# Identity products nobody reads, in TensorE's idle stretches between the token part and the first scan

## The edit

A table names five places, as (round, step), and a number of products for each. At the head of each such step TensorE multiplies the 128x128 identity by itself that many times, into a part of a PSUM bank whose contents nobody reads. `DTX_AT[2]` is 29. 83 products are added; nothing is taken out or moved.

```diff
     TAIL_AT = (2, 5, 6, 8, 9, 9, 11, 13, 17, 22, 25, 26, 29, 29)
     SPLIT_MID = 16
+    BUSY = (((-2, 0), 24), ((-1, 0), 9), ((-1, 26), 36), ((-1, DTX_AT[2]), 6), ((-1, 30), 8))
...
+            def keep_busy(products):
+                for n in range(products):
+                    M(ps_q[:, 1, 0:P], ident[:], ident[:], start=True, stop=True)
+
             def body(b, slot):
                 for s in range(STEPS):
+                    for at, products in BUSY:
+                        if isinstance(b, int) and (b, s) == at:
+                            keep_busy(products)
                     if first(b, -2) and s == U_AT[1] + 1:
                         similarity()
```

## The computation

```python
h = _L0_tok_ref(x, ...)                       # (16, 256, 512)
h = h + _L0_attn_ref(_layernorm(h), ...)      # the Mamba block
h = h + _L0_ffn_ref(_layernorm(h), ...)

def _mamba_fwd(x, ...):
    u = x * rsqrt(mean(x * x)) * norm_w
    xc, z = split(u @ W_in.T)
    xs = silu(conv(xc) + conv_b)
    dBC = xs @ W_x.T                          # low-rank dt, B, C
    dt = softplus(dt_lr @ W_dt.T + b_dt)
    dA = exp(dt[..., None] * A)
    dBx = dt[..., None] * Bm * xs[..., None]
    h_t = dA_t * h + dBx_t; y_t = einsum(h_t, C_t)     # the scan over 256 tokens
    return (ys + xs * D) * silu(z) @ W_out.T + x
```

## Where the time went without the edit

| of the kernel before | |
|---|---|
| time, median of 3 | 3311.76 us |
| profiled execution: its time, its span | 3311.24 us, 3309.5 us |
| TensorE, VectorE, ScalarE, GpSimd busy | 90%, 85%, 71%, 59% |
| last store of the token part issued | 184.3 us |
| TensorE idle ahead of its first work of the layer stage | 20.17 us |
| TensorE idle ahead of the transpositions of `dt * x` | 10.35 us |
| first scan starts | 266.78 us |
| mean granted clock, whole kernel | 0.96 |
| granted clock, 248 to 268 us | 0.50 |

### One profiled run, no edit

How to read it: one execution, slowest core, us unless ns; L and a number is a source line. 1 busy time by engine, 2 the same in 40 slices (tenths; PEclk the granted TensorE clock), 3 DMA queues, 4 the chain that set the end, 5 groups by cost and what they waited for, 6 DMA issues and landing times. The chain is left out here.

```text
span 3309.5 us, 56015 instructions
## 1 busy us (share of the span) xinstructions
PE 2972.9 (90%) x17225; PEld 2619.4 (79%) x17225; DVE 2815.9 (85%) x3266; ACT 2357.8 (71%) x4705; POOL 1961.8 (59%) x1204
## 2 busy tenths in 40 slices
PE   1556676999999999999999999999999999799998
PEld 1545555898898989898988889898988879677776
DVE  8937788999999999998999999999999963377776
ACT  5748898979798888888797978788888730133333
POOL 0034888777676767676777777676767640033343
PEclk9777788999999999999999999999999999899999
DMA  1263554576666666675666676666667575511111
GB/s 41 64 232 123 167 169 144 208 253 222 239 223 242 226 221 246 222 257 208 254 227 239 218 260 213 234 227 227 250 216 262 201 267 190 213 53 52 52 52 59
DMA packets 231615, 634.74 MB, mean 192 GB/s; under 512 B 18465, under 2 KB 109857, under 8 KB 230689
## 3 DMA queue, kind: packets, MB, share of 16 engines
q1 hardware_dynamic: 231328, 631.25, 54.0%
HBM read 574.30 MB, written 56.89 MB: 191 GB/s over the span
## 5 line engine op out<-in xcount | busy, mean ns | idle before, releaser
L923 POOL TENSOR_TENSOR la_y<-la_y,la_z 128x1024 f32<-128x1024 f32 x512 | 1232.7, 2411 | 635.0 <-DVE la_z L1350 626.7
L1340 DVE TENSOR_TENSOR_SCAN la_ps_d<-la_da,la_ps_d 128x1024 f32<-128x1024 f32 x512 | 1171.1, 2287 | 82.6 <-PE la_ps_d L1573 53.4
L1082 ACT ACTIVATE la_da<-la_dt,la_a 128x255 f32<-128x255 f32 x2048 | 872.0, 506 | 0.8 <-DVE la_ps_d L1340 0.3
L1070 ACT ACTIVATE la_dts<-la_dtx_t,la_bc_tok 128x512 f32<-128x512 f32 x1024 | 683.8, 722 | 54.2 <-PE la_ps_d L1573 46.2
L1350 DVE TENSOR_TENSOR la_z<-la_ps_d,la_c_all 128x1024 f32<-128x1024 f32 x512 | 623.9, 1219 | 25.7 <-POOL la_y L923 6.4
L1573 PE MATMUL la_ps_d<-la_ident,la_dts 128*128 128x128 f32 x4096 | 551.3, 279 | 90.3 <-DVE la_z L1350 39.7
L1573 PEld LDWEIGHTS la_ps_d<-la_ident,la_dts 128*128 128x128 f32 x4096 | 483.3, 144 | 156.3 <-issue 78.9
L1597 PE MATMUL la_ps_p<-la_u_t,la_ring 128*128 128x256 f32 x2032 | 491.8, 390 | 24.3 <-DVE la_t L1379 17.0
L1588 PE MATMUL la_ps_q<-la_e_hi,la_x_hi 128*128 128x384 f32 x2048 | 481.3, 356 | 12.8 <-DMA la_e_lo<-wlo_scratch 7.2
L1597 PEld LDWEIGHTS la_ps_p<-la_u_t,la_ring 128*128 128x128 f32 x2032 | 386.0, 196 | 72.8 <-issue 23.4
L1588 PE MATMUL la_ps_q<-la_e_lo,la_x_hi 128*128 128x384 f32 x2048 | 443.0, 337 | 0.0
(11 more groups left out here) (267 smaller groups left out, 3390.5 us busy)
## 6 DMA issues: line engine op xcount, KB each, us to landing
la_e_hi<-whi_scratch SPq DMA_DIRECT2D x246, 768.0 KB, 4.3
la_e_lo<-wlo_scratch SPq DMA_DIRECT2D x246, 768.0 KB, 5.8
la_ring<-in_w_in SPq DMA_DIRECT2D x127, 512.0 KB, 4.6
la_c_all<-c_scratch SPq DMA_DIRECT2D x128, 256.0 KB, 5.9
la_ring<-in_w_out SPq DMA_DIRECT2D x64, 512.0 KB, 6.1
whi_scratch<-la_e_hi SPq DMA_DIRECT2D x32, 384.0 KB, 2.3
wlo_scratch<-la_e_lo SPq DMA_DIRECT2D x32, 384.0 KB, 3.3
ff_h<-h_scratch SPq DMA_DIRECT2D x17, 512.0 KB, 3.6
```

The source lines that it names most:

```text
L923: G.tensor_tensor(y[:, ch], y[:, ch], z[:, s % 2], ALU.add).then_inc(y_added, 1)
L1070: A.activation(dts[:, t % 2, j], dtx_t[:, j, half * HP:(half + 1) * HP], ACT.Copy, scale=bc_tok[:, slot, j, n:n + 1]).then_inc(dts_ready, 1)
L1082: A.activation(da[:, t % DA_SLOTS, i, 1:T], dt[:, slot, c, 1:T], ACT.Exp, scale=a_w[:, c, n:n + 1])\
L1340: V.tensor_tensor_scan(ps_d[:, s % 2], da[:, s % DA_SLOTS].rearrange("p i t -> p (i t)"), ps_d[:, s % 2], 0.0, ALU.mult, ALU.add).then_inc ...
```

## On the chip

Run time stayed within half a per cent, up by 0.22%.

The change makes the kernel slower: 3319.06 us against 3310.74 us, medians of 17 runs each, ratio 1.0022 with a 95% interval of 1.0015 to 1.003 (5.0 to 9.9 us). The forecast was 3311.5 us with 3303 to 3317 around it. The profiled execution of the new kernel took 3323.75 us, the longest of its 17 and 4.7 us above their median, so its trace holds some loss that the median doesn't have.

A forecast was written before the change was run, and what follows sets the result against it. It took a serial chain up to the first scan to bound the kernel, the scans then following one another. Earlier clock -5.0 us plus 5.5 us for the block of 36 gave about +0.5 us: 3311.5 us, range 3303 to 3317.

The forecast's parts named there:

- what the block of 36 costs: Ahead of the dt*x transpositions: 36 products behind the wait for C, starting at half clock, make them 7.0 to 9.5 us late.
- the gain of 2.4 us on the way to the first scan: From the dt*x transpositions to the first scan: at full clock the way loses 0.5, 1.0 and 0.9 us.
- the 5.0 us that the first two blocks: Before the copy of C: an earlier clock from the 24 and 9 products was to bring -5.0 us together.
- the 3.8 us forecast: Early real work, until about 211.4 us: 9 us at half clock shrink by 3.8 us, ScalarE's copies between stay.
- The 9 products were to hold the clock for the low-rank products: Before the low-rank fill at 228.28 us: the 9 products may hold the clock, its second half then saves 1.2 us.
- whatever moves the first scan moves the end: Scan part: scans follow one another with VectorE nearly full, so whatever moves the first scan at 266.78 us moves the end.
- 4.6 to 7.1 us: At the first scan: net delay from the block of 36, after the 2.4 us gained on the way there.
- The 9 us at half clock: Early real work, until about 211.4 us: the stretch at half clock, where 12 passes took what 20 took at full.
- The price of a product: Each identity product on TensorE: two passes, about 0.43 us at half clock and 0.22 us at full.
- fitting their gaps: Blocks of 6 and 8 products: they lie in gaps of 2.5 and 1.9 us that about hold them.

## Afterwards

### Why the prediction was wrong

**The main cause of the slowdown that the runs show is the block of 36 products, which TensorE's queue reaches only behind its wait for ScalarE's copy of C.** Taking the delay away gave about half of the loss back. (C is what the states of the scan are multiplied by.) The copy of C begins at 251.59 us, the block runs from 252.00 for 9.96 us, and the transpositions of `dt * x`, on which the first scan waits, start 10.22 us behind the beginning of that copy, where it was 3.07 us: 7.15 us of delay. With the same 36 products put ahead of the wait (and into another PSUM tile) the distance was 3.07 us again, and the first scan came at 265.17 us, not 270.78; with them left out, at 264.53 us. The medians were 3313.66 and 3314.19 us in place of 3319.06; held against their own runs of the kernel before, 3.6 and 3.3 us of the 7.3 us were given back, with intervals that overlap. The other 4 us or so stay in both kernels, and their cause is open.

**The ledger of the trace.** Before the copy of C: -0.91 us. The block: +7.15. From the first of those transpositions to the first scan at full clock: 8.97 us in place of 11.21, -2.24. First scan: +4.00 us. The clock that falls behind it: +2.38. Fourth scan: +6.38 us, and 6.5 and 6.1 us at the 65th and the 497th. The median time moved by 8.3 us, by the ratio 7.3 us, 5.0 to 9.9.

**Right: what the block of 36 costs.** It was forecast that it stands behind the wait for C, that the clock is at half when it starts, and that it delays the transpositions of `dt * x` by 7.0 to 9.5 us; 7.15 us were measured. So was the gain of 2.4 us on the way to the first scan (2.24).

**Wrong, the step that turned the sum: the 5.0 us that the first two blocks (24 and 9 products) were to bring by an earlier clock.** They brought nothing. From TensorE's first real work of the layer stage, the transpositions of its input, to the copy of C the kernel took 50.13 us before and 50.44 us after; with these two blocks alone it was 49.88 us, and without either, with the 36 alone or with the 6 and 8 alone, 49.90 and 50.07 us. The 0.91 us by which C came earlier are the 1.22 us by which the first real work began earlier (201.15 against 202.37), as the token part's output arrived sooner in that execution, less 0.31. Three things took the 5.0 us away:

- The first block raised the clock at about 194 us, while it ran, and was over at 198 us. TensorE stood idle for 3.14 us, and at about 200.9 us the clock fell, just ahead of the real work at 201.15; 12 records ran in 204 to 208 us, as at half clock before. The forecast needed a clock that rises in the block and stays. 24 products were sized at half clock, 10.3 us; they took 7.14 us because they raised the clock, and so they ended too early.
- Where the block did reach the real work (38 products, 11.3 us), the clock stayed up and the way through the fill-ins of element 0 got 3.2 us shorter, near the 3.8 us forecast. But ScalarE then waited 2.0 us for the transfer of an expert's weights that it splits between two steps of the chain, and 1.2 us were left at the copy of C. The chain was taken as TensorE's; a transfer sits in it. In the changed kernel, too, ScalarE waited 0.9 us there.
- The 9 products were to hold the clock for the low-rank products, whose 6.38 us were to shrink by 1.2 us. They ended at 222.5 us, 4.3 us ahead of them, the clock fell at about 224.8 us all the same, and the low-rank products took 6.95 us. Without the 9, with the 36 alone or with the 6 and 8 alone, they took 6.98 and 6.87 us, so the difference to the 6.38 us of the kernel before is not made by the 9 products.

**Not borne out: that whatever moves the first scan moves the end.** Five kernels (the 36 left out; the 36 ahead of the wait; a first block of 38 and no 36; the 24 and 9 alone; the 6 and 8 alone) took 0.3 to 2.3 us less than before from that first real work to the first scan, and none is faster: their ratios are 0.9999 to 1.0014. The scans don't follow the first at a fixed distance: in the changed kernel the offset went from 4.0 us at the first scan to 6.4 at the fourth, and with the 6 and 8 alone from 2.2 us early to 1.3 us late.

**The sum itself.** Of 4.6 to 7.1 us the middle is 5.85, so that -5.0 and it make +0.85 us and not +0.5; and the 3311.5 us stated lie 0.3 us below the 3311.76 from which the forecast started, not above. The 9 us at half clock shrink by 3.6 us, and not 3.8, if 12 records become 20. The price of a product, 0.43 us at half clock and 0.22 at full, held: 38 records ran in 4.00 us at full clock, 0.21 us for the two of a product. None of this turned the forecast.

**Missed: what the blocks of 6 and 8 do behind the first scan.** They were taken as fitting their gaps and for no more. They fit, and the clock is at full until the first scan; then TensorE works in short pieces, and the clock falls at 272.6 us, rises at 276.0 and falls again at 279.4, just ahead of the fill-in for element 1 (32 products of its input projection). Before, it was at half there and rose at 272.9 us, in time for that fill-in at 274.90. That fill-in took 8.65 us in place of 7.14, and the fourth scan lost 2.4 us more than the first. With these two blocks alone the first scan was 0.9 us closer to the copy of C and the fourth 3.5 us further from the first; without them (only the 36, or only the 24 and 9) nothing was lost between the first and the fourth. With the first block of 38 and no 36, the same two blocks cost 0.9 us there and the fill-in took 7.14 us, so it isn't a fixed price. What it costs of the whole time is less than the runs tell apart: with the two blocks alone the kernel took 3308.67 against 3308.39 us, and at the 17th scan the loss was gone.

The Trainium skill, "TensorE: Matmul & The Clock Gate", section "What's actually happening", says that the throttled clock is the default and activity releases it, and that the hardware's count of activity runs on freely and isn't started by the kernel. The traces agree: in the changed kernel the first block got its full clock about 3.2 us after its start, the 36 products about 3.5 us after theirs (0.56 in 252 to 256, 1.00 in 256 to 260), and the same first block of the kernel with 24 and 9 products alone, which began at 190.72, only about 6 us after its own. The blocks of 24, 36 and 38 all had the clock rise while they ran, but which of the following pieces gets it is not decided by them alone.

**The range** ended at 3317 us. With the 5.0 us at zero and the 2.4 us behind the first scan added, the same sum gives +4.9 + 2.4 = +7.3 us, 3318 us on a median of 3310.7; both steps that failed failed to the same side. That this meets the measured 7.3 us is in part luck, as taking the 7.15 us of delay away gave back only about half of it.

**Still open.** Three kernels without the delay (36 products left out, or moved ahead of the wait, or left out with a first block of 38) have ratios of 1.0012, 1.0011 and 1.0008, though their traces have the fourth scan 0.3 and 0.9 us late and 1.7 us early, and no stall added in the loop. 3 to 4 us are not accounted for. In the one trace without the 36 products, 2.8 us are lost between the 17th and the 65th scan; why is not known. The executions of one kernel lie 8 to 21 us apart, so one trace of each can't settle it. All four kernels that have the first two blocks and lack the delay are at 1.0008 to 1.0014, the one with the 24 and 9 alone among them, and the kernel with the 6 and 8 alone is at 0.9999; whether it is the products or their place in the instruction stream stays open.

### What to carry to other kernels

Work put into an engine's idle stretch to keep its clock up has to stand ahead of the wait that makes the stretch. Behind it, it runs when the wait ends, in front of the work that had been waited for: 10 us of products went into 2.7 us of slack. Ahead of it, it delayed nothing in the trace, and still no kernel here got faster. Size a block at the clock that it ends with, see that it reaches the next real work, and ask what else waits there before counting the gain; and where only the instruction count changes, compare the traces past the edit as well.

### What the runs showed that I had not expected

**A loop that the edits don't touch changed with the number of products ahead of it.** With 36 products alone, five of the six passes of the loop of paired rounds began with a stall in the middle of the output projection: from its first to its fourth scan it was 16.3 to 18.3 us in place of 12.1 to 13.3, and the kernel took 3341.66 us, 22.6 us more than with all 83 products. With 24 and 9 products it was 1.3 us a pass. With 83, 61, 47 or 14 products nothing of it was seen. The loop's code and its waits are the same in all of them, and the idle time has no releaser in the timeline.

The DMA records of the same traces say what the time may go into. In all eight kernels, the one before included, every pass but the first begins with TensorE idle for 2.2 to 3.0 us, and a transfer of 16 KB on the instruction queue q8 starts within half a microsecond of it (at 1191.4 us for the idle stretch from 1191.67 to 1194.07 us, in the kernel before). The next such transfer starts 6 to 8 us later and takes 0.9 to 1.2 us. In the kernel before and in the five without the effect, TensorE is idle for at most 0.2 us around it. With the 36 alone it lies inside a second idle stretch of 2.4 to 4.4 us in all five passes, and most of the output projection behind that stretch runs at half clock. With the 24 and 9 alone, idle stretches of 0.9 to 2.8 us stand at it or just behind it in four of the five. So the stall looks like a wait for instructions, whose place in the loop moves with what stands ahead of it; that they come together is shown, that the one makes the other is not.

The Trainium skill, "Advanced Engine Details and Errata", section "ISA Cache", states that an instruction cache has only two lines, of 16 KB or 256 instructions each, and that it is larger on TensorE. The transfers in these traces are of 16 KB each. That would let the place of the loop's code in such a line decide whether a refill falls on the path; no run here tests it.
